# Where GpSimd makes the decayed k and q of chunks six and seven, in a gated delta rule kernel on one core

### What is the reference?

```python
q = _l2norm(q) * DK ** (-0.5)
k = _l2norm(k)
def step(S, xs):
    qt, kt, vt, gt, bt = xs
    S = S * jnp.exp(gt)[..., None, None]
    kS = jnp.einsum('bhk,bhkv->bhv', kt, S)
    S = S + bt[..., None, None] * kt[..., :, None] * (vt - kS)[..., None, :]
    o = jnp.einsum('bhk,bhkv->bhv', qt, S)
    return (S, o)
_, o = jax.lax.scan(step, S0, (tm(q), tm(k), tm(v), tm(g), tm(beta)))
...
o = o * jax.lax.rsqrt(var + 1e-06) * norm_w * _silu(z)
return o.reshape(B, T, value_dim) @ W_out
```

### What does the change do?

Of the seven `decayed(c)`, those of chunks one to five stay in the recurrence. Those of chunks six and seven are issued at the head of the next iteration, behind the scaling of k (`ke`) and ahead of the copy of the taps. The wait for the recurrence's last output (`s_aw`) stays, now ahead of the last chunk's `gate_z`. Nothing is computed otherwise, and the count in `s_kqe` that the other engines wait for is the same, seven for each key head.

```diff
-            for c in range(1, NC):
+            for c in range(1, 6):
                 decayed(c)
             passed()
             with pool.Fori(0, NK) as i:
...
                         op = g.tensor_tensor(ke[:, e, of], knat[:, of], m.eg[:, 1, bass.ds(2 * i + e, 1), of].rearrange("p h c -> p (h c)")
                                              .unsqueeze(2).broadcast_to([P, NC // 2, P]), ALU.mult)
                     op.then_inc(s_ke, 1)
+                for c in (6, 7):
+                    decayed(c)
                 pool.wait_ge(s_conv, i * 4 + 4)
...
                 pool.wait_ge(s_egr, i * 16 + 32)
                 for c in range(1, NC):
-                    if c < NC - 1:
+                    if c < 6:
                         pool.wait_ge(s_su, i * 14 + 2 * c + 1)
-                    else:
-                        pool.wait_ge(s_aw, i * NC + NC)
-                    passed()
-                    decayed(c)
+                        passed()
+                        decayed(c)
                     if c == 5:
...
                     gate_z(c - 1)
                     if c == 4:
                         rsqrt_outputs(i, 0)
+                pool.wait_ge(s_aw, i * NC + NC)
                 gate_z(NC - 1)
                 rsqrt_outputs(i, 1)
                 totals(i + 1)
```

### What does the profiler show before the change?

How to read it: one execution, slowest core, us unless ns; L and a number is a source line. 1 busy time by engine, 2 the same in 40 slices (tenths; PEclk the granted TensorE clock), 3 DMA queues, 4 the chain that set the end, 5 groups by cost and what they waited for, 6 DMA issues and landing times.

```text
span 1985.1 us, 43838 instructions
## 1 busy us (share of the span) xinstructions
PE 1780.7 (90%) x14798; PEld 1286.3 (65%) x14838; DVE 1405.1 (71%) x2477; ACT 990.8 (50%) x2744; POOL 704.2 (35%) x874
## 2 busy tenths in 40 slices
PE   4568886888879999999999999999999999999997
PEld 3236764333445567687687787777876877877776
DVE  5776774111257567878888888888788888888886
ACT  1002223777611236566565665565565656655654
POOL 5730002110040123362461542633624615426335
PEclk9789997999979999999999999999999999999999
DMA  6625663000022310110110101101101001011010
GB/s 251 223 84 189 184 194 110 22 21 11 1 64 72 93 62 2 43 43 0 43 37 6 43 0 43 43 0 43 43 0 43 37 6 43 0 43 43 0 64 21
DMA packets 76372, 112.40 MB, mean 57 GB/s; under 512 B 24332, under 2 KB 57756, under 8 KB 73122
## 3 DMA queue, kind: packets, MB, share of 16 engines
q1 hardware_dynamic: 72810, 102.95, 15.7%
q0 software_dynamic: 3072, 8.39, 1.3%
q10 hardware_dynamic: 446, 0.48, 0.1%
HBM read 86.22 MB, written 28.73 MB: 58 GB/s over the span
## 4 chain that ended last, share of the span: by engine, by line
PE 51%; POOL 7%; DVE 5%; ACT 5%; issue 4%; DMA 0%; ACTq 0%; POOLq 0%; DVEq 0%; SPq 0%
PE ps L1324 9%; PE ps L1381 4%; PE ps L1618 3%; PE ps L1515 3%; POOL kq_decayed L1840 3%; PE ps L1605 3%; PE ps L1620 3%; PE ps L1371 3%; PE ps L1589 3%; PE ps L1594 2%; ACT gmask_Q L1760 2%; PE ps L1555 2%; PE ps L1398 2%; PE ps L1408 2%; PE ps L1425 2%
## 5 line engine op out<-in xcount | busy, mean ns | idle before, releaser
L1840 POOL TENSOR_TENSOR kq_decayed<-conv,decay_rows 128x256 f32<-128x256 f32 x238 | 213.4, 918 | 459.8 <-PE ps L1618 459.8
L1968 DVE SCALAR_TENSOR_TENSOR conv<-raw,tap_st,conv 128x1024 f32<-128x1024 f32 x202 | 280.5, 1389 | 3.6
L1324 PE MATMUL ps<-xnT,w_conv_st 128*128 128x512 f32 x544 | 248.2, 600 | 0.7 <-issue 0.7
L817 DVE TENSOR_REDUCE m_part<-ps 128x1 f32<-128x640 f32 (+7 forms) x176 | 176.3, 1027 | 67.7 <-PE ps L668 51.4
L999 ACT ACTIVATE probs<-ps 128x1024 f32<-128x1024 f32 (+7 forms) x256 | 146.0, 661 | 58.5 <-PE ps L934 29.0
L1324 PEld LDWEIGHTS ps<-xnT,w_conv_st 128*128 128x128 f32 x544 | 99.0, 192 | 101.9 <-issue 97.4
L1381 PE MATMUL ps<-w_z_st,xnT 128*128 128x256 f32 x512 | 150.4, 396 | 0.0
L1639 ACT COPY raw<-ps 128x512 f32<-128x512 f32 x136 | 80.5, 592 | 126.4 <-PE ps L1324 125.7
L904 POOL DMA_INDIRECT slot_outputs<-scratch_slots_y,token_slots x32 | 30.6, 956 | 316.8 <-POOLq L497 207.3
L1371 PE MATMUL ps<-w_out_st,xn_nat 128*128 128x256 f32 x544 | 126.0, 385 | 6.8 <-ACT xn_nat L1672 6.8
L1026 DVE COPY oT<-ps 128x1024 f32<-128x1024 f32 x8 | 9.8, 1225 | 172.2 <-PE ps L921 172.2
(11 more groups left out here) (356 smaller groups left out, 4364.4 us busy)
## 6 DMA issues: line engine op xcount, KB each, us to landing
decay_rows<-scratch_egc SPq DMA_DIRECT2D x17, 1024.0 KB, 4.7
w_conv_st<-in_w_conv SPq DMA_DIRECT2D x17, 512.0 KB, 5.4
scratch_slots_x<-yacc SPq DMA_DIRECT2D x8, 1024.0 KB, 14.8
slot_rows<-scratch_slots_x SPq DMA_DIRECT2D x16, 512.0 KB, 4.9
scratch_slots_y<-slot_outputs SPq DMA_DIRECT2D x16, 512.0 KB, 3.7
w_gate_up<-in_gu SPq DMA_DIRECT2D x8, 768.0 KB
w_gate_up<-in_gu SPq DMA_DIRECT2D x32, 192.0 KB
k_nat_decayed<-in_gu SPq DMA_DIRECT2D x22, 256.0 KB, 2.8
```

The lines of the kernel that those rows point to most:

```text
L817: dve.tensor_reduce(dst, src, AX.X, ALU.max).then_inc(s_max, 1)
L1324: mm = pe.matmul(ps[:, 6 + n % 2, :], wc[:, k, (n // 2) * P:(n // 2 + 1) * P], m.xnT[:, k, (n % 2) * HALF:(n % 2 + 1) * HALF], start=k == ...
L1840: op = g.tensor_tensor(kqe[:, e, :, at], cv[:, 0:2, at], egr[:, e, at].unsqueeze(1).broadcast_to([P, 2, P]), ALU.mult)
L1968: op = dve.scalar_tensor_tensor(out=cv[:, t, :], in0=raw[:, t, at:at + T], scalar=tap[:, t, at:at + 1], in1=cv[:, t, :], op0=ALU.mult, op1 ...
```

### How long did it take before?

| | |
|---|---|
| median of three runs | 1992.08 us (1991.59 to 1992.61) |
| the profiled execution's own time | 1986.88 us |
| its span in the profile | 1985.1 us |
| TensorE matmul busy | 1780.7 us (90%) |
| VectorE busy | 1405.1 us (71%) |
| ScalarE busy | 990.8 us (50%) |
| GpSimd busy | 704.2 us (35%) |
| GpSimd `kq_decayed` (L1840), 238 operations | 213.4 us |
| GpSimd `o` times silu(z) (L1932), 128 operations | 92.4 us |
| GpSimd's share of the chain that ended last | 7%, of which L1840 3% |
| TensorE's share of that chain | 51% |

### Did it help?

Run time went up by 0.78%.

Over ten runs each, the changed kernel took 2008.47 us (2002.35 to 2014.78) and the kernel before 1992.51 us (1984.51 to 1998.84). The ratio is 1.0078, with a 95% interval of 1.0058 to 1.0098: the change makes the kernel slower by about 16 us. The profiled execution took 2006.8 us, its span is 2005.0 us (before: 1985.1 us).

The account below looks back on a forecast made before the run. TensorE was taken as the busy engine, waiting at each iteration's end for a chain begun on GpSimd. Gain 22.0 - 2.1 = 19.9 us from 1992.1 us gave 1972.2 us, between 1967 and 1981, with chance 0.92 for faster.

Parts of the forecast that it names:

- The decayed operations of chunks six and seven stand in front of the roots that VectorE and then TensorE wait for.: Iteration's end: GpSimd's operations of 3.39 and 1.42 us delay the variance roots; VectorE waits 26.1 us, TensorE 22.0 us.
- Of the 4.81 us taken off GpSimd, TensorE can use only its own wait, 22.0 us in all.: Iteration's end: most of the 4.81 us is slack; VectorE can use 1.63 us, TensorE 1.38 us, ceiling 22.0 us.
- sixteen times 1.38 us: TensorE's predicted usable wait before transposing the second half of the outputs, 22.0 us spread over 16 iteration ends.
- The scaling of k now runs under VectorE's scaling of the outputs, which costs 2.1 us.: Iteration boundary: VectorE's scaling can take 1.74 us instead of 1.23, costing up to 0.26 us; 16 x 0.13 = 2.1 us.
- the 19.9 us predicted: Whole kernel: predicted net gain, the 22.0 us of TensorE's wait less 2.1 us for slower scaling of the outputs.
- The way to the other side that the prediction thought strongest: Iteration's head: GpSimd's moved operations slow VectorE 1.97 us against 1.38 gained, giving 2001.5 us; chance of slower 0.03.
- The loads of decay factors that now start later have that time and the solve too. I expect no new wait.: Iteration's head: later decay-factor loads fit in GpSimd's 12.56 us idle before the triangular solve's result, plus the solve; no wait added.

### Why was the prediction wrong?

**The measured outcome and its cause.** The change made the kernel slower by 0.78% (2008.47 us against 1992.51 us). The cause is that SyncE's load of the next key head's conv weights stands, in program order, behind a wait for the seventh `decayed`, which the change moved from the recurrence's end to the last place of the next iteration's head. The weights were then issued 3.54 us ahead of their use, behind a megabyte of decay rows, and took 5.4 us to land. TensorE idled 28.7 us for them over 15 iterations, and its clock fell to the lower level behind three of these gaps, which cost 1.7 us each. With that load alone taken ahead of the wait, and all else as in the changed kernel, the kernel took 1967.1 us beside 1986.54 us before, a ratio of 0.9896.

**The decayed operations of chunks six and seven stand in front of the roots that VectorE and then TensorE wait for.** Right. VectorE's wait for the roots fell from 26.1 us to 1.9 us, and TensorE's wait for VectorE, 22.0 us before, vanished.

**Of the 4.81 us taken off GpSimd, TensorE can use only its own wait, 22.0 us in all.** Right for the gain itself: with the weights loaded ahead of the wait the ratio of 0.9896 is 1.04% or 20.7 us of 1992.5. The split was not sixteen times 1.38 us but fifteen times 1.25 us and once 3.26 us. Each iteration that had the wait went from 77.96 to 76.71 us with the weights loaded first, and the last wait fell to 0.52 us. The gain on GpSimd was itself smaller than its 4.81 us: measured from the start of the recurrence's last matmuls (line 1620) to the end of the roots, 1349.70 - 1339.08 = 10.62 us became 1361.12 - 1353.25 = 7.87 us. Four products with silu(z), which now run for the most part beside VectorE's convolution, took 4.76 us, 1.19 each instead of 0.73. It didn't matter, since VectorE was busy until 1362.38 anyway.

**The scaling of k now runs under VectorE's scaling of the outputs, which costs 2.1 us.** The collision is real: VectorE's scaling has a median of 1.45 us instead of 1.23, and in the iteration looked at GpSimd's scaling of k took 6.00 us instead of 4.89 and VectorE's silu multiply behind it took 2.06 us instead of 1.22. It cost nothing that can be seen: with the weights loaded first an iteration was shorter by the whole 1.25 us of the old wait. The term of 2.1 us was too large, and a gain of 15 x 1.25 + 2.74 = 21.5 us stood in the profile in place of the 19.9 us predicted. The way to the other side that the prediction thought strongest, the four moved operations slowing VectorE by more than the wait was worth, did not happen either: with these operations left out of the loop the ratio was 0.9899, with them done and the weights loaded first 0.9896.

**"The loads of decay factors that now start later have that time and the solve too. I expect no new wait."** This is the step that failed. It is true of the decay rows: no engine waited for them in the changed kernel. But it looked only at the load that uses the moved signal, and not at those behind it in SyncE's program. The conv weights' load was issued 14.75 us before TensorE needed it, and 3.54 us before in the changed kernel, with 5.4 us to land. The wait of 28.7 / 15 = 1.91 us outweighs the 1.25 us gained an iteration, and the fallen clock adds to it (10.55 us instead of 8.85 for the first projections in such an iteration, three times).

The trace of the kernel before held enough to see this coming. By the prediction's own account GpSimd would arrive at the head as much earlier as the moved operations take, and so end them near 1356.1, where the scaling of k ended before. An estimate from there: the weights' load is issued some 0.9 us later, as behind the end of the moved operations in the changed kernel, and lands 5.4 us after that, near 1362.4. TensorE, 1.26 us earlier than its 1361.70, would be ready near 1360.4 and wait some 2 us.

**What of the lateness is the wait, what the transfer ahead.** Both are needed. With the weights still behind the wait but issued ahead of the decay rows they landed in 3.5 us instead of 5.4, and the kernel took 1969.41 us beside 1987.03 us. With GpSimd's work untouched and both loads held back to the head of the iteration it took 2052.12 us beside 1987.03 us, and with the weights alone held back 1988.48 us beside 1986.54 us. In that last kernel the load was issued 3.52 us ahead of its use, as late as in the changed one. So neither where GpSimd does its work nor a load issued 3.5 us ahead makes the loss, but such a load behind a megabyte that was issued 0.65 us earlier.

### What carries over to other kernels?

When an operation moves, list every engine that waits for the semaphore it raises, and then read on in each of those programs: all that stands behind the wait moves too, the loads above all, whether it needs the operation or not. For each such load compare the time from its issue to the first use with the time to landing, and take the landing time from a place where the same transfers are in flight, as the 5.4 us in the trace of the kernel before. Here the cheap cures were to put the load that needs nothing ahead of the wait (1967.1 us) or to put the operations that raise the count ahead of the scaling of k (1964.23 us).

### What did the runs show of the hardware?

- Of two loads issued some 0.6 us apart the later one pays. The 512 KB of conv weights landed in 5.4 us (median) behind the 1 MB of decay rows, in 3.5 us ahead of them, and in 3.2 us alone, where they were issued some 22 us after the rows. The rows took 4.8 us when issued first and 5.5 us when issued second; with the weights issued 11.9 us later they took 4.7 us. The Trainium skill (DMA: Bandwidth & Descriptors, section Queues, rings and completion order) says that the descriptors of one issuing engine are consumed in ring order on each DMA engine; the traces agree, in that the load issued first lost 0.1 to 0.3 us and the later one 2.2 us (weights) or 0.8 us (rows).
- Gaps of some 2 us can cost TensorE its full clock, and the length of the gap alone does not decide it. In the changed kernel the granted clock fell to 0.50 behind gaps of 1.91, 1.92 and 2.21 us and stayed at 1.00 behind gaps of 1.98, 1.99 and 2.11 us. In the kernel before with both loads held back it fell in 13 of 15 iterations, behind gaps of 2.17 to 2.53 us, and stayed behind two of 2.47 and 2.50 us. There a gap of some 1.26 us also stood some 11 us ahead of each of them but the first. Whether that, the phase of the work or something else decides was not tried.
- GpSimd's busy time did not change (704.2 us before, 704.1 us after) though its decayed operations fell from 213.4 us to 181.4 us. The products with silu(z) grew from 92.4 us to 120.6 us and the scaling of k from 79.4 us to 96.0 us, while a small operation of 128x8 ahead of the scaling of k (L1907) fell from 17.8 us to 3.1 us. Beside VectorE's convolution a decayed operation took 1.72 us instead of 0.73 in the kernel before, and the products that came into its place took 1.19 us each in the changed kernel instead of 0.73. So an operation moved out of such a stretch can hand the slowdown to the next one.
